# Multi-head attention on one core: the values' products moved between the two turns of a tile, the turn back ahead of the output, two buffers of exponentials

### What does this kernel compute?

```python
def _L0_xattn_ref(q, k, v, Wq, bq, Wk, bk, Wv, bv, Wo, bo):   # q = layernorm(x), k = v = ctx_1024
    qh = _split(q @ Wq.T + bq, 16)
    kh = _split(k @ Wk.T + bk, 16)
    vh = _split(v @ Wv.T + bv, 16)
    score = jnp.einsum('bhqd,bhkd->bhqk', qh, kh) / jnp.sqrt(jnp.float32(8))
    attn = jax.nn.softmax(score, axis=-1)
    out = jnp.einsum('bhqk,bhkd->bhqd', attn, vh)
    return out.transpose(0, 2, 1, 3).reshape(B, S, 128) @ Wo.T + bo
...
x = x + _L0_xattn_ref(_layernorm(x), ctx_1024, ctx_1024, ...)
```

### What was edited?

In TensorE's loop body the turn back of tile n-2 and the output of tile n-3 come right behind the scores, and the values' products of tile n-1 go between the first and the second turn of tile n. The exponentials get a second buffer, so that the exponential of tile j waits for the products of tile j-2 and no longer j-1. ScalarE now makes `OT` of tile n-2 ahead of the first exponential of tile n, and VectorE subtracts ahead of the inverse sums. The waits on `p_y` follow the new order: the output waits for the copy of the tile before, the turn back for `OT` of the tile before and the copy of two tiles before. No arithmetic is added or taken away.

```diff
-        D, PT = [sb(f"D{i}", [P, H * S]) for i in range(2)], sb("PT", [P, H * S])
+        D, PT = [sb(f"D{i}", [P, H * S]) for i in range(2)], [sb(f"PT{i}", [P, H * S]) for i in range(2)]
...
             def exponential(j, h):
                 act.wait_ge(t_ps, 2 * j + h + 1)
-                if h == 0 and j >= 1:
-                    act.wait_ge(o_ps, j)
-                nc.scalar.activation(PT[:, h * 512:(h + 1) * 512], p_t[:, :], ACT.Exp, scale=SCALE).then_inc(pT_ready, 1)
+                if h == 0 and j >= 2:
+                    act.wait_ge(o_ps, j - 1)
+                nc.scalar.activation(PT[j % 2][:, h * 512:(h + 1) * 512], p_t[:, :], ACT.Exp, scale=SCALE).then_inc(pT_ready, 1)
...
@@ ScalarE's loop body
                 if tile(n - 3):
                     copy_y(n - 3)
+                if tile(n - 2):
+                    turned(n - 2)
                 if tile(n):
                     exponential(n, 0)
...
-                if tile(n - 2):
-                    turned(n - 2)
@@ VectorE's loop body
                 if tile(n + 1):
                     largest(n + 1)
+                if tile(n + 1):
+                    subtract(n + 1)
                 if tile(n - 1):
                     inverse_sums(n - 1)
...
-                if tile(n + 1):
-                    subtract(n + 1)
@@ TensorE
             def output(j):
                 pe.wait_ge(oT_ready, j + 1)
+                if j >= 1:
+                    pe.wait_ge(y_out, j)
...
             def turn_back(j):
                 pe.wait_ge(o_ready, j + 1)
                 if j >= 1:
-                    pe.wait_ge(y_out, j)
+                    pe.wait_ge(oT_ready, j)
+                if j >= 2:
+                    pe.wait_ge(y_out, j - 1)
@@ TensorE's loop body
                 if tile(n + 1):
                     scores(n + 1)
-                if tile(n - 1):
-                    weigh(n - 1)
+                if tile(n - 2):
+                    turn_back(n - 2)
                 if tile(n - 3):
                     output(n - 3)
                 if tile(n):
                     turn(n, 0)
                 for g in due(n, "asked"):
                     queries(g)
-                if tile(n - 2):
-                    turn_back(n - 2)
+                if tile(n - 1):
+                    weigh(n - 1)
                 for g in due_keys(n):
                     keys(g)
```

More of the change, by code:

```diff
@@ L555, in weigh @@
                         for b in range(2):
-                            ins = nc.tensor.matmul(p_o[b * S:(b + 1) * S, i * VW:(i + 1) * VW], PT[:, i * P + b * S:i * P + (b + 1) * S],
+                            ins = nc.tensor.matmul(p_o[b * S:(b + 1) * S, i * VW:(i + 1) * VW], PT[j % 2][:, i * P + b * S:i * P + (b + 1) * S],
                                                    V2[:, g % V_RING * NB + t * 2 + b, i, :], start=True, stop=True)
```

### What does the profiler show before the change?

The page is one execution under the profiler, slowest core; times in us unless marked ns, Lnnn a source line. Parts: engine busy times, 40 slices in busy tenths (PEclk is TensorE's granted clock), DMA queues, the critical chain, the costliest instruction groups (busy, mean ns, idle before and its releaser), DMA issues. The chain is left out here.

```text
span 1416.5 us, 33030 instructions
## 1 busy us (share of the span) xinstructions
PE 1140.7 (81%) x10552; PEld 871.4 (62%) x10553; DVE 925.8 (65%) x2868; ACT 726.6 (51%) x1440; POOL 591.3 (42%) x655
## 2 busy tenths in 40 slices
PE   6999868999279848999554797459997589985998
PEld 3666558999146738999422464349997356651333
DVE  5766585666368595666664399675665698845774
ACT  3656445666145335666334565526663356644675
POOL 4221135453574115545376099324543777310000
PEclk9999968999689958999777899659998699996999
DMA  4232012222244212223556142202223322100000
GB/s 119 56 89 68 5 60 56 68 70 65 69 149 157 99 53 60 70 69 68 107 119 130 35 128 79 60 19 70 69 70 89 102 53 61 31 8 2 18 20 23
DMA packets 107590, 97.14 MB, mean 69 GB/s; under 512 B 28497, under 2 KB 89298, under 8 KB 107282
## 3 DMA queue, kind: packets, MB, share of 16 engines
q1 hardware_dynamic: 88818, 56.58, 15.0%
q0 software_dynamic: 13472, 27.37, 8.4%
q10 hardware_dynamic: 5184, 11.72, 2.4%
HBM read 68.07 MB, written 23.86 MB: 65 GB/s over the span
## 5 line engine op out<-in xcount | busy, mean ns | idle before, releaser
L1076 POOL DMA_INDIRECT L_ffn_e_xin<-normed_rows,L_ffn_row_token x224 | 211.6, 945 | 273.7 <-PE L_ffn_e_p_x L1144 187.3
L1113 DVE TENSOR_TENSOR L_ffn_e_hT<-L_ffn_e_p_h,L_ffn_w_b 128x512 f32<-128x512 f32 x224 | 155.0, 692 | 144.3 <-PE L_ffn_e_p_h L1138 143.9
L1138 PE MATMUL L_ffn_e_p_h<-L_ffn_e_xT,L_ffn_e_w 128*128 128x128 f32 x1792 | 242.4, 279 | 0.2 <-issue 0.2
L1150 PE MATMUL L_ffn_e_p_y<-L_ffn_w_w,L_ffn_e_hT 128*128 x1792 | 236.1, 275 | 0.0
L1138 PEld LDWEIGHTS L_ffn_e_p_h<-L_ffn_e_xT,L_ffn_e_w 128*128 128x128 f32 x1792 | 224.0, 196 | 0.3 <-issue 0.3
L1100 ACT ACTIVATE L_ffn_e_hT<-L_ffn_e_hT 128x512 f32<-128x512 f32 x224 | 141.2, 630 | 161.6 <-DVE L_ffn_e_hT L1113 157.4
L1150 PEld LDWEIGHTS L_ffn_e_p_y<-L_ffn_w_w,L_ffn_e_hT 128*128 128x128 f32 x1792 | 217.5, 192 | 0.1
L1096 ACT ACTIVATE L_ffn_e_w<-L_ffn_w_w 128x512 f32 x224 | 137.4, 617 | 86.4 <-PEq L89 74.6
L170 POOL DMA_INDIRECT L_xattn_rows<-expert_rows,slot_back x128 | 128.3, 1002 | 58.2 <-issue 35.0
L438 DVE TENSOR_REDUCE L_xattn_mx<-L_xattn_p_s 128x16 f32<-128x1024 f32 x64 | 78.3, 1224 | 71.3 <-PE L_xattn_p_s L540 71.0
L310 POOL TENSOR_TENSOR residual<-residual,L_xattn_ysb 128x128 f32<-128x128 f32 x64 | 29.2, 457 | 172.0 <-ACT L_xattn_ysb L343 171.9
(11 more groups left out here) (354 smaller groups left out, 2058.7 us busy)
## 6 DMA issues: line engine op xcount, KB each, us to landing
expert_rows<-L_ffn_e_y SPq DMA_DIRECT2D x224, 64.0 KB, 1.6
L_xattn_cT<-in_ctxT_dram SPq DMA_DIRECT2D x32, 256.0 KB, 3.2
L_ffn_w_w<-in_L_ffn_w_dram SPq DMA_DIRECT2D x14, 512.0 KB, 4.5
normed_rows<-L_ffn_r_xn SPq DMA_DIRECT2D x24, 256.0 KB, 2.3
L_ffn_w_w<-in_L_ffn_w_dram ACTq DMA_DIRECT2D x8, 768.0 KB, 5.1
L_xattn_c<-in_ctx_dram SPq DMA_DIRECT2D x16, 256.0 KB, 5.2
L_xattn_Km<-L_xattn_KT SPq DMA_DIRECT2D x251, 16.0 KB
L_ffn_e_xin<-normed_rows,L_ffn_row_token POOLq DMA_INDIRECT x224
```

What stands on the lines that cost most here:

```text
L1076: nc.gpsimd.indirect_dma_start(out=xin[:, i % D, :], out_offset=None, in_=kit.normed[:, :], in_offset=bass.IndirectOffsetOnAxis(ap=r.row_t ...
L1113: nc.vector.tensor_tensor(hT[s][:, :, :], p_h[s % 2][:, :].rearrange("p (k t) -> p k t", t=P), kit.B1[:, bass.ds(expert[u + 2], 1), :].squ ...
L1138: ins = nc.tensor.matmul(p_h[s % 2][:, k * P:(k + 1) * P], w1[s][:, k * P:(k + 1) * P], xT[:, s, :], start=True, stop=True)
L1150: ins = nc.tensor.matmul(p_y[s % 2][:, 0:C], hT[(s + 2) % D][:, k, :], kit.W2[:, bass.ds(expert[u], 1), k, :].squeeze(1), start=(k == 0), ...
```

### How long did it take before?

| | us |
|---|---|
| median of 3 runs | 1413.78 (1413.57 to 1414.62) |
| the profiled execution's own time | 1418.58 |
| its span | 1416.5 |
| PE busy, of the span | 1140.7 (81%) |
| PE weight loads (PEld) | 871.4 (62%) |
| VectorE (DVE) | 925.8 (65%) |
| ScalarE (ACT) | 726.6 (51%) |
| GpSimd (POOL) | 591.3 (42%) |
| DMA, mean rate | 69 GB/s |

### What happened to the run time?

Change in run time: -0.71%.

The changed kernel takes 1404.41 us (median of 5 runs, 1402.54 to 1407.09), the kernel before 1413.57 us (1411.14 to 1414.62): a ratio of 0.9929, 95% interval 0.9908 to 0.9949, so 9.2 us less. Later runs of the kernel before on the same chip spread from 1409.26 to 1420.05 us around 1415. The profiled executions differ by more, 16.0 us of span, since that of the kernel before took 1418.58 us, 5.0 above its median, and that of the changed kernel 1402.54, the shortest of its five.

| stage, us | before | after | difference |
|---|---|---|---|
| first attention, to the router's first matmul behind it | 177.5 | 164.9 | -12.6 |
| layers between, untouched | 909.3 | 912.9 | +3.6 |
| last attention, to its last copied output | 188.8 | 181.4 | -7.4 |
| last feed-forward layer, untouched | 140.9 | 141.3 | +0.4 |

The account below looks back on a forecast made before the run. TensorE was taken to set the pace in both attentions, so only its gaps could close: per attention six steady groups at 1.0 us plus 2 us at the ends, 8, so 16 us for both: 1398 us, range 1388 to 1409.

Parts of the forecast that it names:

- The sum of the gaps: TensorE's waits ahead of the turn back (0.7 us), second turn (0.21) and next scores (0.3) close: about 1.2 us a group.
- The ends: Last tiles of each attention, with no group's work to cover the exponential: about 0.5 us each, 2 us per attention.
- The limits: Faster steps run into the 16 key DMAs, then VectorE, dense in the last layer: 1.0 us a group counted.
- The way to slower: Turn back waits for `O`, 0.3 us more than the old gaps in each of 64 tiles: 1433 us; slower 0.07.

### Why was the prediction right in its mechanism and off in its terms?

From 1413.78 us, 1398 us (1388 to 1409) were forecast, from waits of TensorE alone, and 1404.41 were measured. The mechanism was right: TensorE sets the pace, the change takes away no work, and four tiles of the first attention fell from 18.16 to 17.41 us because its gaps closed. The main cause of the 9.2 us is that the two moves do together what neither does alone. The values' products fill the time in which the second turn (of the differences `D`) waited for the first exponential, and the turn back (of the weighted values `O`), ahead of the output, no longer waits for the copy of the output. With the products put back behind the scores, the second turn stood for the exponential again, since in some steps little or nothing was left between the two turns: 0.55 us in the step that turns rows and 0.98 us in the tiles behind the last full group. That kernel took 1412.42 us, no better than before. With the products moved and the turn back left in its old place, the turn back still stood 0.23 us, in one step of four 0.86 us, for the copy, and the kernel took 1423.89 us, worse than before. VectorE's new order carries nothing: with it undone the kernel took 1405.73 us. The second buffer of exponentials was in all these runs, and its share was not tried.

- **The sum of the gaps, 1.2 us for a group of four tiles, counted as 1.0.** The three gaps (0.23 us ahead of the turn back in three steps of four, 0.21 us ahead of the second turn, some 0.3 us ahead of the scores behind the queries) closed as described. But a group of the first attention gained only 0.75 us. The term that was missing is the price of the products' new neighbours: behind the 128-column transposes of the first turn the first weight load of the 64-column products comes only after 0.17 us of idleness, where before the products stood behind the scores and shared their wait. In the step with the values' projection nearly all of the 0.23 us went that way: 4.57 to 4.51 us. A needless small 64-column product in each tile, two changes of form, cost 0.37 us instead of 0.065 us and so priced a change at about 0.15 us; three steps of four at that price make 0.45 us, about what is missing from the 1.2. The Trainium skill states it in "TensorEngine Tiling (Array Packing)", section "Key Properties": changing the tiling mode drains TensorE. The traces agree, with 0.15 to 0.17 us for it here. A prediction could have taken this off from the rows of the kernel before: the 0.17 us that it took as usual ahead of the scores stands in every tile where 64-column loads follow 128-column products.
- **The ends, 2 us for each attention, by 0.5 us a tile.** They were worth more. The tiles behind the last full group went from 4.32 to 3.57 us, because the second turn had waited 0.62 us there for the exponential and the turn back 0.23 us, and only 0.17 us came in; no row of those tiles had been read. From the first scores of the last four-tile group to the end, the first attention gained 5.3 us and the last one 4.8 us. Of these, 3.0 and 2.5 us came behind the last scores, where the last outputs no longer wait one behind the other; there the granted clock differed too, 0.81 and 0.90 in the first attention. The stretches ahead of the full groups gave 1.3 and 3.0 us in the traced pair (one trace of each kernel), again with unlike clocks (0.86 and 0.92 in the last group of that stretch of the last attention).
- **The limits, key DMAs and VectorE in the last layer.** Both were named, and both together were priced at 0.2 us a group (1.2 counted as 1.0). The DMAs made two of the first attention's six groups 18.50 and 18.04 us long instead of 17.41, so 1.7 us. VectorE cost the whole gain of the groups in the last attention: 91.8 us for five groups against 91.4 before. It was busy for 19.18 of 19.86 us in one of them, `O` came late, and the turn back waited for it for 7.5 us in that attention, 3.6 of them in these groups. With the additions of the experts' rows left out there, the first three groups were 1.5 us shorter with the change than without it; with them they were 1.9 us longer. A busy VectorE alone is not enough for that, though: with the products put back behind the scores and the additions in, the five groups took 89.9 us, VectorE was busy for 17.19 of 18.23 us in the first, and TensorE did not wait for `O` in them. The new place of the products leaves `O` less time: they begin 1.94 us behind the first load of the scores instead of 1.05, and the next turn back of `O` stands right behind the next scores. In that run the additions also stayed short, at most 1.07 us in these groups against 3.57; which of the two decided was not tried.
- **The way to slower, the turn back waiting for `O` in every tile.** This is the wait that appeared, but only in the early part of the last attention, where VectorE is nearly full, and behind the last scores. In the steady groups of the first attention no such wait is listed.
- **The size.** 16 us were forecast and 9.2 measured. By stage it was 6 us for the groups and 2 for the ends of each attention. The traced pair shows 6.0 and 6.6 us in the first attention and -0.4 and 7.8 in the last one (five groups there; with the one ahead of them 1.8 and 5.6), 20.0 together, of which the untouched layers gave 4.0 back. A second pair of traces of the first attention shows 2.8 and 6.4 (173.8 us without the change, 164.6 with it, in the two runs without the additions in the last attention). The difference in the groups lies in the first trace of the kernel before, where the key DMAs were late in one group (20.07 us instead of 18.16) and the step behind it ran at a granted clock of 0.71 (a group of 19.45 us), neither of them in the second. So the groups were forecast too large, most in the last layer, and the ends too small; that 1404.41 lies within the forecast range is owed in part to these two errors, which point in opposite ways. That the traced pair moved by 16.0 us and the medians by 9.2 lies in the executions that were traced: the one of the kernel before took 5.0 us more than its median and that of the changed kernel 1.9 us less. How the medians' 9.2 us divide between the two attentions stays open.

### What carries over to other kernels?

When an engine's program order is changed to close one gap, look at what then stands between the producer and the consumer of every other hand-over in the loop: here either move alone left or opened a gap that only the other closed. Count the changes between array forms along TensorE's loop body, before and after, and give each its price from the trace. And when the pace-setting engine becomes faster, compare the new period with the busy time of the next engine stage by stage: where VectorE already needed 16 to 17 of 18.2 us, five groups together won nothing.

### What did the runs show of the hardware?

A change of TensorE from 128-column to 64-column products left 0.17 us without a weight load even though nothing was waited for; the profile mostly puts it down as "issue". A lone 64-column product between two sets of 128-column ones, so a change there and back, added 0.37 us to a step, against 0.065 us for the same product among its own kind. That is 0.15 us for a change on average; behind a set of 32 short 64-column products no idleness is listed ahead of the next 128-column load.

VectorE's additions of two tensors in SBUF, a median of 0.35 us each, took up to 3.57 us in the changed kernel and up to 1.82 us in the kernel before; over the six traces with these additions the longest one took 3.50 to 3.57 us in three and 1.82 to 2.11 in three. While four of them took 4.48 us together, GpSimd ran an indirect fetch and three elementwise operations one behind the other. That the two block each other was not tried by itself here. The Trainium skill, "SBUF — State Buffer", section "SBUF: two separate sides", has VectorE operations with two SBUF inputs and GpSimd operations that read SBUF share one pair of ports under an exclusive lock; the trace agrees as far as that VectorE's operations from PSUM in the same groups kept their length (the largest 1.21 to 1.22 us).
